# Two gated layers with a mixture of experts: the last 256 tokens through all experts, the rest dispatched

## The chip, the cores and the metric

The kernel runs on one core of a Trainium2 chip. The metric is the device time of one launch in microseconds, the median of several runs. Engines: TensorE (PE in the profile; PEld its weight loads), VectorE (DVE), ScalarE (ACT), GpSimd (POOL), and SyncE (SP), which issues transfers.

## What is computed

The input x has 4 sequences of 512 tokens, 128 wide. Two layers each add a gated cross-attention and a gated feed-forward part; the second feed-forward part is what the change is about. The reference of it, cut:

```python
logits = normed @ router_w.T; probs = softmax(logits)
top_v, top_i = top_k(probs, 2)
gates = softmax(top_v)
comb = sum(one_hot(top_i, 8) * gates[..., None], axis=1)
for e in range(8):
    y = swiglu(normed, gate_up_w[e], down_w[e])      # 128 -> 2 x 384 -> 128
    out = out + comb[:, e, None] * y
out = out + swiglu(normed, shared_gate_up_w, shared_down_w)   # 128 -> 2 x 128 -> 128
x = x + tanh(g_ffn[1]) * out
```

## The kernel before

All 2048 tokens stay in SBUF as 16 tiles of 128 tokens (NT = 16, T = 4 tiles to a sequence, B = 4 sequences). Each engine has its own instruction stream, and the streams meet in semaphores alone. For the second layer's attention and routing, `skewed` (L97) turns a table of stages with slots (C_PE, C_ACT, C_DVE, C_POOL) into each engine's order: stage at slot plus tile number, sorted. Attention runs tile by tile; its last VectorE stage `add` (L999 to L1008) adds to x and takes the statistics. The layer norm, the transposes (`turn`), router logits, the choice of two experts (`route`, L1026 to L1042), the rank of each token in its expert (`rank`) and the slot in HBM (`slots`, L1044 to L1059) are done for a sequence of four tiles at a time. GpSimd then scatters each tile's rows twice, once per chosen expert, into the HBM tensor `dispatched_rows` (L806): 32 indirect transfers.

VectorE computes from the counts which 256-row tile belongs to which expert (L1063 to L1089). TILES = 23 is the number of tiles that suffices for any routing. SyncE waits for all scatters, then loads one tile after another into a ring of four (L486). Per tile, called a step here, TensorE transposes the rows (`turn`, L1486, 4 instructions), multiplies by gate and up weights of the tile's expert, whose number it reads into a register (`gate_up`: 18 matmuls, 256 wide, weights and rows each as high and low fp16 halves), and by the down weights (`down`: 18 matmuls, 128 wide). ScalarE copies the transposed rows (L698), applies silu (L707) and makes the high half (L703); VectorE multiplies (L1127, the product of the hidden layer), makes the low half (L1138) and takes the result out of PSUM (L1135); GpSimd scatters it back to `expert_rows` by token (L831, two transfers a step). TensorE's order in a step is turn(s + 2), gate_up(s + 1), down(s - 1).

The shared expert runs by sequence: 12 instructions of 128 columns and 6 of 512 on TensorE, silu (L688) and high half (L684) on ScalarE, product (L1107), low half (L1102) and addition to x (L1098) on VectorE. SH = 2: sequences 0 and 1 are done ahead of the steps, while rows are dispatched, sequences 2 and 3 behind them, while the last rows are on their way. Last, SyncE loads all expert rows (L491, L494), VectorE scales and adds them for three sequences (L1153, L1161, L1162), ScalarE and GpSimd for the fourth (L717, L841), and SyncE stores x (L500, L504).

Of the kernel before, what the change touches and what calls it, by code (L numbers as in the profile page):

```python
# [14 lines left out]
ds = bass.ds  # L15
# [18 lines left out]
REG = B * S + TP  # L34
TILES = (2 * B * S + E * (TP - 1)) // TP
# [17 lines left out]
SH = 2  # L53
# [31 lines left out]
C_FIRST = 3  # L85

# [10 lines left out]
def skewed(n, every, at):  # L97


    return [(stage, i) for _, i, stage in sorted((every * i + slot, i, stage) for stage, slot in at.items() for i in range(n))]  # L100


def build(nc, x_in, ctx_in, mask_in, gx_in, gf_in, wq0_in, wkv0_in, wr0_in, wv0_in, wo0_in, wk1_in,
# [8 lines left out]
    with ExitStack() as ctx:  # L112
# [124 lines left out]
        gate = sb("gates", [P, NT, 2])  # L237
        ef = sb("expert_of", [P, T, 2])
# [201 lines left out]
        def _(eng):  # L440
# [39 lines left out]
            eng.wait_ge(sent, 16 * 2 * NT)  # L480
# [9 lines left out]
            for b in (0, B - 1, *range(1, B - 2)):  # L490
                eng.dma_start(yk[:, b * T:(b + 1) * T, :], ytok_v[:, b * T:(b + 1) * T, :]).then_inc(x_loaded[b], 16)  # L491
            for t in range(T):
                n = (B - 2) * T + t
                eng.dma_start(yk[:, n:n + 1, :], ytok_v[:, n:n + 1, :]).then_inc(rows_loaded[t], 16)  # L494
            for b in (*range(B - 2), B - 1):
                if b < B - 1:
                    eng.wait_ge(sum_done, b + 1)
                else:
                    eng.wait_ge(last_added, 2)
                eng.dma_start(out_v[:, b * T:(b + 1) * T, :], x[:, b * T:(b + 1) * T, :]).then_inc(stored, 16)  # L500
            for t in range(T):
                n = (B - 2) * T + t
                eng.wait_ge(sum_done, B - 2 + t + 1)
                eng.dma_start(out_v[:, n:n + 1, :], x[:, n:n + 1, :]).then_inc(stored, 16)  # L504
            eng.wait_ge(stored, 16 * (B - 1 + T))

        @block.scalar
        def _(act):
# [7 lines left out]
            def normalise(b, ready, done):  # L516

                act.wait_ge(ready, b + 1)
                for t in range(b * T, (b + 1) * T):
# [112 lines left out]
            for stage, t in skewed(NT, C_EVERY, C_ACT):  # L632
                b = t // T
# [11 lines left out]
                elif stage == "norm2" and t % T == T - 1:  # L645
                    normalise(b, ffn_rstd, ffn_normed)
# [15 lines left out]
                elif stage == "high" and t % T == T - 1:  # L662
                    act.wait_ge(ffn_affine, b + 1)
                    act.activation(pay[:, b * T:(b + 1) * T, 0:D // 2].bitcast(F16), xh[:, b * T:(b + 1) * T, :],
                                   ACT.Copy).then_inc(ffn_high, 1)
                elif stage == "turn_out" and t % T == T - 1:
                    for h in range(2):
                        act.wait_ge(ffn_turned, 2 * b + h + 1)
                        act.activation(ntt[:, h, b * S:(b + 1) * S], bank[6 + h][:, :], ACT.Copy).then_inc(ffn_turned_out, 1)
                elif stage == "exp_logits" and t % T == T - 1:  # L670
                    act.wait_ge(route_shifted, b + 1)
                    act.activation(prob[:, b * T:(b + 1) * T, :], prob[:, b * T:(b + 1) * T, :], ACT.Exp,
                                   scale=1.0 / WS).then_inc(route_exp, 1)
# [6 lines left out]
            def shared_act(b0, b1):  # L680
                for b in range(b0, b1 + 1):
                    if b > b0:
# [940 lines left out]
```

## Time and profile before

| What | us |
|---|---|
| median of 3 runs | 325.78 (325.61 to 328.27) |
| span of the profiled execution | 340.8 |
| busy: PE, DVE, ACT, POOL | 262.2, 223.2, 192.8, 156.2 |

The span runs from the first to the last instruction of one execution under the hardware profiler; no time of its own beyond the span is given for it. The page divides the span into 40 slices of 8.52 us. The chain follows the last instruction back to what released it, and so on. The ends of matmuls are modelled; "issue" is time in which an engine waited for nothing that the profile shows, "remote" and "another core or an unknown queue" are waits whose releaser it doesn't show.

### The profile page before, as it was taken

How to read it: one execution, taken by the hardware profiler on the slowest of the kernel's cores; microseconds unless marked ns; L12 is line 12 of the kernel's file. 1: busy time of each engine (PE TensorE's matmuls, PEld its weight loads, DVE VectorE, ACT ScalarE, POOL GpSimd, SP SyncE). 2: the span in 40 equal slices, each digit the busy share in tenths (PEclk: the TensorE clock that was granted, in tenths of full speed). 3: DMA queues.
4: the chain of work that ended last, by engine and by line, in shares of the span. 5: the costliest groups of instructions: out<-in, count | busy, mean ns of one | idle time of the engine just before them, and what ended most of it. 6: DMA issues, size and time to landing. Idle time of an engine off the chain costs nothing.

```text
span 340.8 us, 7125 instructions
## 1 busy us (share of the span) xinstructions
PE 262.2 (77%) x2207; PEld 190.8 (56%) x2207; DVE 223.2 (65%) x687; ACT 192.8 (57%) x454; POOL 156.2 (46%) x208
## 2 busy tenths in 40 slices
PE   7788986978998869999887326129999999998610
PEld 3553433555775546868566212116988888886310
DVE  4386198848877557889997466332756567576366
ACT  3764899875676689768654242024745554655230
POOL 2514395035426285340147577700356565575611
PEclk9799998999999999999995556557999999999765
DMA  7780003003299999950000111131222122210083
GB/s 199 233 343 5 3 0 123 2 1 124 95 179 176 179 167 190 187 78 3 2 32 32 34 39 55 53 73 34 58 78 71 51 62 79 66 37 27 5 260 110
DMA packets 37795, 30.24 MB, mean 89 GB/s; under 512 B 3312, under 2 KB 35442, under 8 KB 37120
## 3 DMA queue, kind: packets, MB, share of 16 engines
q1 hardware_dynamic: 35120, 25.38, 34.8%
q0 software_dynamic: 2496, 4.26, 3.8%
q8 instruction: 20, 0.33, 0.4%
q10 hardware_dynamic: 144, 0.15, 0.2%
q14 instruction: 15, 0.12, 0.1%
HBM read 14.68 MB, written 16.00 MB: 90 GB/s over the span
## 4 chain that ended last, share of the span: by engine, by line
PE 41%; DVE 25%; issue 9%; ACT 8%; another core or an unknown queue 6%; DMA 4%; POOL 4%; SPq 1%; POOLq 0%; DVEq 0%; ACTq 0%
PE bank L1168 35%; POOL expert_rows L831 2%; DMA region_q<-expert_rows 2%; DVE region_k L898 2%; DMA wr<-in 2%; DVE region_x L1127 2%; DVE top L897 2%; PE bank L1486 2%; DVE bn_raw L856 1%; ACT x_hat L520 1%; DVE x L1153 1%; ACT region_k L703 1%; DVE nm L985 1%; DVE region_k L987 1%
## 5 line engine op out<-in xcount | busy, mean ns | idle before, releaser
L1168 PE MATMUL bank<-w_high,region_k 128*128 (+1 forms) x308 | 35.3, 228 | 23.0 <-DVE region_k L1102 17.8
L1168 PE MATMUL bank<-w_scaled,w_high 128*128 128x256 f16 x276 | 48.3, 279 | 1.2 <-ACT w_scaled L698 1.0
L1168 PEld LDWEIGHTS bank<-w_high,region_k 128*128 128x128 f16 x308 | 26.9, 101 | 28.2 <-DVE region_k L1102 19.3
L831 POOL DMA_INDIRECT expert_rows<-region_k,slot_dest x24 | 26.3, 1098 | 34.4 <-DVE region_k L1135 25.5
L806 POOL DMA_INDIRECT dispatched_rows<-region_t,slot x32 | 32.0, 1000 | 17.3 <-issue 9.2
L1168 PE MATMUL bank<-w_scaled,w_low 128*128 128x256 f16 x138 | 38.5, 279 | 0.0
L1138 DVE TENSOR_TENSOR region_k<-region_x,region_k 128x768 f16<-128x768 f32 x23 | 22.0, 958 | 23.1 <-ACT region_k L703 21.1
L698 ACT ACTIVATE w_scaled<-bank 128x512 f16<-128x512 f16 x23 | 13.7, 597 | 36.4 <-remote 22.9
L1168 PE MATMUL bank<-filler 128*128 128x512 f16 x94 | 27.9, 417 | 4.0 <-DVE region_k L898 2.4
L831 POOL DMA_INDIRECT expert_rows<-region_x,slot_dest x22 | 22.9, 1040 | 17.1 <-issue 9.0
L1168 PE MATMUL bank<-w_low,region_k 128*128 (+1 forms) x154 | 30.3, 226 | 0.0
L1168 PEld LDWEIGHTS bank<-w_scaled,w_high 128*128 x276 | 26.3, 100 | 5.5 <-issue 2.2
L754 POOL TENSOR_TENSOR w_low<-w_scaled,w_high 128x512 f16<-128x512 f32 (+1 forms) x23 | 26.2, 1154 | 5.5 <-ACT w_high L532 5.3
L1127 DVE SCALAR_TENSOR_TENSOR region_x<-bank,region_w 128x768 f32<-128x768 f32 x23 | 21.9, 951 | 6.6 <-ACT region_w L707 6.2
L743 POOL TENSOR_SCALAR minus_mean_rstd<-mean_var 128x4 f32<-128x4 f32 x16 | 3.1, 192 | 49.0 <-DVE mean_var L859 30.1
L520 ACT ACTIVATE x_hat<-x,minus_mean_rstd,rstd 128x128 f32<-128x128 f32 x48 | 19.7, 481 | 5.0 <-POOL minus_mean_rstd L746 5.0
L703 ACT ACTIVATE region_k<-region_x 128x768 f16<-128x768 f32 x23 | 19.2, 837 | 4.1 <-DVE region_x L1127 4.1
L1168 PEld LDWEIGHTS bank<-v_blocks,region_k 128*128 128x128 f32 x128 | 17.2, 208 | 3.3 <-ACT region_k L654 2.1
L1168 PE MATMUL bank<-v_blocks,region_k 128*128 128x36 f32 x128 | 18.2, 291 | 0.9 <-DVE region_x L996 0.7
L707 ACT ACTIVATE region_w<-bank 128x768 f32<-128x768 f32 x23 | 18.4, 802 | 0.0
L789 POOL TENSOR_TENSOR region_w<-region_k,rope_b 128x128 f32<-128x128 f32 x16 | 7.4, 463 | 23.6 <-DVE rope_b L943 19.5
L1168 PEld LDWEIGHTS bank<-filler 128*128 128x128 f16 x94 | 8.9, 107 | 15.6 <-DVE region_k L898 5.1
(240 smaller groups left out, 712.8 us busy)
## 6 DMA issues: line engine op xcount, KB each, us to landing
dispatched_rows<-pad_rows SPq DMA_DIRECT2D x8, 1179.0 KB, 20.6
w_scaled<-in SPq DMA_DIRECT2D x5, 1024.0 KB, 8.7
w_scaled<-dispatched_rows SPq DMA_DIRECT2D x23, 131.0 KB
region_q<-expert_rows SPq DMA_DIRECT2D x3, 512.0 KB, 5.2
x<-in SPq DMA_DIRECT2D x4, 256.0 KB, 4.1
region_w<-in SPq DMA_DIRECT2D x2, 512.0 KB, 7.3
out<-x SPq DMA_DIRECT2D x3, 256.0 KB, 2.8
w_scaled<-in SPq DMA_DIRECT2D x1, 704.0 KB, 4.1
```

The costliest lines, as they stand in the source:

```text
L520: last = act.activation(xh[:, t, :], x[:, t, :], ACT.Identity, bias=nmr[:, t:t + 1], scale=rstd[:, t:t + 1])
L698: act.activation(xdt[:, v, :], xt_ps, ACT.Copy).then_inc(rows_turned_out, 1)
L703: act.activation(hsplit[:, v, 0:HB], hid[:, v, :], ACT.Copy).then_inc(hidden_high, 1)
L707: act.activation(sil[:, 1 - v, :], gu_ps[1 - v][:, 0:HB], ACT.Silu, scale=1.0 / WS).then_inc(silu_done, 1)
L754: pool.tensor_tensor(wl[:, c], wf[:, r], wh[:, c], ALU.subtract).then_inc(w_low_done, 1)
L789: pool.tensor_tensor(qk[:, q, :, 0:NROT], rpa[:, q, :, :], rpb[:, q, :, :], ALU.add).then_inc(rope_done, 1)
L806: pool.indirect_dma_start(disp, bass.IndirectOffsetOnAxis(slot[:, b * T + t, c:c + 1].bitcast(U32), 0), pay[:, b * T + t, :], None).then_i ...
L831: pool.indirect_dma_start(ytok, bass.IndirectOffsetOnAxis(dst[:, n, h:h + 1].bitcast(U32), 0), yv[n % 4][:, h * D:(h + 1) * D], None, boun ...
L897: link(dve.max(top8[:, :], src))
L1127: dve.scalar_tensor_tensor(hid[:, v, :], gu_ps[v][:, HB:2 * HB], 1.0 / WS, sil[:, v, :], ALU.mult, ALU.mult).then_inc(hidden_done, 1)
L1138: dve.tensor_tensor(hsplit[:, v, HB:2 * HB], hid[:, v, :], hsplit[:, v, 0:HB], ALU.subtract).then_inc(hidden_low, 1)
L1168: return pe.matmul(o, l, r, start=start, stop=stop)
```

## The change

Tokens of the last two tiles (14 and 15) are dispatched no more. They go through all eight experts in SBUF, one step of 256 tokens for each expert (dense step), with static weight addresses, and VectorE adds each expert's result to x by the token's share of it, which is zero for six of eight. Room for dispatched tokens shrinks to 14 tiles: 28 scatters, TILES = 21. The order of steps is three dense ones, 21 of rows, five dense ones. Routing goes in groups of 4, 4, 4, 2 and 2 tiles; the last has no ranks and slots. Tables C_PE_AT, C_ACT_AT, C_DVE_AT and C_POOL_AT move single stages of the last groups. The shared expert is done whole ahead of the steps, after the fourth group's slots, and VectorE's placing of tiles, packing of windows and gates stand between its sequences. The sums of expert rows stand on VectorE between and behind the last steps (eight tiles), on ScalarE and GpSimd behind them (six tiles in two groups). The core of the diff:

```diff
+DT = TP // P
+NS = NT - DT
+REG = NS * P + TP
+TILES = (2 * NS * P + E * (TP - 1)) // TP
-SH = 2
+GROUPS = ((0, 4), (4, 8), (8, 12), (12, NS), (NS, NT))
+SPARSE = len(GROUPS) - 1
+TURN_BANK = ((6, 7), (6, 7), (6, 7), (0, 1), (4, 5))
+DENSE_FIRST = 3
+STEPS = [("dense", e) for e in range(DENSE_FIRST)] + [("rows", n) for n in range(TILES)] + [("dense", e) for e in range(DENSE_FIRST, E)]
...
+C_DVE_AT = {("affine", 13): 20.8, ("shift_logits", 11): 20.9, ("low", 13): 21.0, ("route", 11): 21.4, ("slots", 11): 21.6,
+            ("shift_logits", 13): 21.8, ("affine", 15): 22.0, ("low", 15): 22.1, ("route", 13): 22.2, ("shift_logits", 15): 22.4,
+            ("route", 15): 22.5, ("slots", 13): 22.9}
+C_POOL_AT = {("rstd2", 13): 19.4, ("rstd2", 15): 21.5, ("send2", 7): 21.6, ("send", 11): 21.7, ("send2", 11): 21.8, ("send", 13): 21.9}
...
-            eng.wait_ge(sent, 16 * 2 * NT)
+            eng.wait_ge(sent, 16 * 2 * NS)
...
+            for g in (2, 0, 3, 1):
+                n = slice(*GROUPS[g])
+                eng.dma_start(yk[:, n, :], ytok_v[:, n, :]).then_inc(x_loaded[g], 16)
+            for g, ready, count in ((0, sum_done, 1), (2, last_added, 2), (1, sum_done, 2), (3, last_added, 4),
+                                    (SPARSE, rows_ready, len(STEPS))):
...
@@ ScalarE @@
-            shared_act(0, SH)
-            for s in range(-2, TILES):
+            for b in range(B + 1):
...
+            for s in range(-2, len(STEPS)):
...
+                if ahead[0] == "rows" and late:
+                    rows_out_of(s + 2)
-            shared_act(SH, B)
+            for g in (2, 3):
+                act.wait_ge(x_loaded[g], 32)
...
@@ GpSimd @@
+            for k, (g, c) in enumerate(((2, 0), (2, 1), (3, 0), (3, 1))):
...
+                pool.tensor_tensor(x[:, n, :], x[:, n, :], yk[:, n, c * D:(c + 1) * D], ALU.add).then_inc(last_added, 1)
...
@@ VectorE @@
+            tiles_counted()
+            between = {1: tiles_placed, 2: windows_packed, 3: gates_of_all}
+            for b in range(B + 2):
+                if b in between:
+                    between[b]()
...
+            for s in range(len(STEPS) + 2):
...
+                        for u in range(DT):
+                            last = dve.scalar_tensor_tensor(x[:, NS + u, :], bank[7][:, u * D:(u + 1) * D], comb[:, u, n:n + 1],
+                                                            x[:, NS + u, :], ALU.mult, ALU.add)
...
+                if s == len(STEPS) - 1:
+                    sum_rows(0)
+                elif s == len(STEPS):
+                    sum_rows(1)
...
@@ TensorE @@
             pe.wait_ge(w_low_done, CHUNKS)
-            shared_pe(0, SH)
+            pe.wait_ge(slots_ready, SPARSE)
+            pe.wait_ge(route_shifted, len(GROUPS))
+            for b in range(B + 1):
...
+                else:
+                    w = [[v[:, n, i * P:(i + 1) * P] for v in gu_w] for i in range(NF)]
+                    xa, xb = (ntt[:, h, NS * P:NT * P] for h in range(2))
...
+                late = s == first - 1
+                if late:
+                    down(s - 1, None)
+                    pe.wait_ge(tiles, 2)
+                    load_window(0)
+                    e = experts()
+                    load_window(1)
+                    turn(0)
...
-            pe.wait_ge(hidden_done, TILES)
-            shared_pe(SH, B)
```

## Rows read from the trace of the kernel before

**Rows 1.** Head of the page: span, granted clock in 40 slices, chain by engine.
```profile
span 340.8 us, 7125 instructions
...
PEclk9799998999999999999995556557999999999765
...
PE 41%; DVE 25%; issue 9%; ACT 8%; another core or an unknown queue 6%; DMA 4%; POOL 4%; SPq 1%; POOLq 0%; DVEq 0%; ACTq 0%
```

**Rows 2.** Chain in order of time, 186 to 252 us: start, us, what.
```profile
188.01 4.24 another core or an unknown queue
...
219.37 5.60 another core or an unknown queue
...
230.09 4.02 PE bank L1168 x18
```

**Rows 3.** Timeline of the middle: start, us, engine, line, what, [idle before <- releaser].
```profile
194.15 0.38 DVE L1007 BATCH_NORM_AGGREGATE mean_var<-bn_raw 128x2 f32<-128x6 f32 x4
...
217.29 0.69 DVE L1107 SCALAR_TENSOR_TENSOR region_w<-bank,region_w 128x512 f32<-128x512 f32 x1 [2.38 <-remote]
...
196.64 1.10 POOL L806 DMA_INDIRECT dispatched_rows<-region_t,slot  x1 [0.16 <-issue]
...
221.15 0.96 POOL L806 DMA_INDIRECT dispatched_rows<-region_t,slot  x1 [0.30 <-issue]
...
206.46 1.01 PE L1168 MATMUL bank<-region_p,w_high 128*128 128x512 f16 x2
...
223.66 70.50 SPq L486 DMA_DIRECT2D w_scaled<-dispatched_rows  x23
```

**Rows 4.** Timeline of VectorE in the steps: products of hidden layers.
```profile
235.90 0.96 DVE L1127 SCALAR_TENSOR_TENSOR region_x<-bank,region_w 128x768 f32<-128x768 f32 x1 [6.18 <-ACT region_w L707]
...
252.02 0.95 DVE L1127 SCALAR_TENSOR_TENSOR region_x<-bank,region_w 128x768 f32<-128x768 f32 x1
...
312.47 0.95 DVE L1127 SCALAR_TENSOR_TENSOR region_x<-bank,region_w 128x768 f32<-128x768 f32 x1
```

**Rows 5.** Chain in order of time, 252 to 312 us.
```profile
255.38 2.98 PE bank L1168 x36
258.37 0.22 PE bank L1486 x4
```

**Rows 6.** Timeline of VectorE: attention, placing, shared expert, gates.
```profile
171.76 0.34 DVE L1000 SCALAR_TENSOR_TENSOR x<-bank,tanh_gates,x 128x128 f32<-128x128 f32 x1
...
211.61 0.42 DVE L1072 TENSOR_TENSOR region_x<-c,tiles_upto 128x256 f32<-128x256 f32 x1
...
214.74 0.17 DVE L1089 CAST tile_pack_i<-tile_pack 128x6 int32<-128x6 f32 x1
...
218.68 0.69 DVE L1102 TENSOR_TENSOR region_k<-region_w,region_k 128x512 f16<-128x512 f32 x1 [0.70 <-ACT region_k L684]
...
225.68 0.74 DVE L1098 SCALAR_TENSOR_TENSOR x<-bank,tanh_gate_ws,x 128x512 f32<-128x512 f32 x1
...
319.67 0.34 DVE L1142 TENSOR_SCALAR gate_den<-gate_exp 128x16 f32<-128x16 f32 x1
...
320.48 0.23 DVE L1145 SCALAR_TENSOR_TENSOR gates<-gate_exp,tanh_gates,gate_den 128x16 f32<-128x16 f32 x1
```

**Rows 7.** Timeline of the tail: VectorE, GpSimd and SyncE.
```profile
314.33 0.96 DVE L1138 TENSOR_TENSOR region_k<-region_x,region_k 128x768 f16<-128x768 f32 x1 [0.58 <-ACT region_k L703]
...
328.32 2.31 DVE L1153 SCALAR_TENSOR_TENSOR x<-region_q,gates,x 128x128 f32<-128x128 f32 x8 [0.59 <-DMA region_q<-expert_rows]
331.41 4.26 DVE L1153 SCALAR_TENSOR_TENSOR x<-region_q,gates,x 128x128 f32<-128x128 f32 x8 [0.77 <-DMA region_q<-expert_rows]
...
337.93 0.35 DVE L1162 SCALAR_TENSOR_TENSOR x<-region_q,gates,x 128x128 f32<-128x128 f32 x1
...
331.30 2.79 POOL L841 TENSOR_TENSOR x<-x,region_q 128x512 f32<-128x512 f32 x2 [8.44 <-ACT region_q L717]
...
324.14 1.47 SPq L491 DMA_DIRECT2D region_q<-expert_rows  x3
```

More of the change, by code:

```diff
@@ L693, in _, with rows_out_of @@
+            def rows_out_of(s):
+                act.wait_ge(rows_turned, STEPS[s][1] + 1)
+                wait(act, up_made, s - 1)
+                act.activation(xdt[:, s % 2, :], xt_ps, ACT.Copy).then_inc(rows_turned_out, 1)
+            for s in range(-2, len(STEPS)):
                 v = s % 2
-                if s + 2 < TILES:
-                    act.wait_ge(rows_turned, s + 3)
-                    wait(act, up_made, s + 1)
-                    act.activation(xdt[:, v, :], xt_ps, ACT.Copy).then_inc(rows_turned_out, 1)
+                ahead = STEPS[s + 2] if s + 2 < len(STEPS) else ("", 0)
+                late = ahead[1] < 2
+                if ahead[0] == "rows" and not late:
+                    rows_out_of(s + 2)
@@ new lines, in windows_packed @@
+            def windows_packed():
+                for h in range(2):
+                    last = dve.tensor_scalar(tw[:, :, 4 * h:4 * h + 4],
+                                             te[:, 4 * h:4 * h + 4 * ROUNDS].rearrange("p (i j) -> p i j", j=4),
+                                             float(E - 1), None, ALU.min)
+                link(last)
+                link(dve.tensor_tensor(tw[:, :, :], tw[:, :, :],
+                                       c32[:, C_P8:C_P8 + 8].rearrange("p (a j) -> p a j", a=1).to_broadcast((P, ROUNDS, 8)),
+                                       ALU.mult))
+                link(dve.tensor_reduce(tpack[:, :], tw[:, :, :], AX.X, ALU.add))
+                dve.tensor_copy(te_i[:, :], tpack[:, :]).then_inc(tiles, 1)
@@ L1502, in gate_up, with down @@
                 last.then_inc(up_made, 1)
-            def down(n, expert):
-                w = [[v[:, ds(expert, 1), i * D:(i + 1) * D].rearrange("p e n -> p (e n)") for v in dn_w] for i in range(FC)]
-                pe.wait_ge(hidden_low, n + 1)
-                wait(pe, rows_ready, n)
+            def down(s, expert):
+                kind, n = STEPS[s]
+                if kind == "rows":
+                    w = [[v[:, ds(expert, 1), i * D:(i + 1) * D].rearrange("p e n -> p (e n)") for v in dn_w] for i in range(FC)]
+                else:
+                    w = [[v[:, n, i * D:(i + 1) * D] for v in dn_w] for i in range(FC)]
+                pe.wait_ge(hidden_low, s + 1)
+                wait(pe, rows_ready, s)
                 for h in range(2):
```

540 lines of the change are left out of this document (277 added, 263 removed).

## Prediction

> **What bounds the kernel now.** I read the head of the page and its chain first. The span is 340.8 us; TensorE has 41% of the chain, and "another core or an unknown queue" 6%, which is 20.4 us [rows 1]. The reader is to see that this is one core with no other, so these are waits on something the profile doesn't record at its place. The median of the three timed runs is 325.78 us, 15.0 us under the span. I make the sum on the profiled times first and then say what of it holds in a timed run.
>
> The chain in order of time [rows 2] puts the largest unknown waits between 188 and 225: 4.24 and 5.60 us. In that stretch GpSimd scatters token rows without a pause [rows 3]: 20 scatters from 196.64 to 221.15, one each 1.29 us. TensorE has started the shared expert's first matmuls at 206.46, but VectorE's first product of them starts at 217.29, its wait of 2.38 us put down to "remote". So TensorE's signals seem to arrive late while GpSimd scatters; I call them late signals. The row loads begin at 223.66, the first expert tile's products at 230.09 at half clock (4.02 us for 18 matmuls [rows 2]), and the first hidden product on VectorE starts at 235.90 [rows 4]. From the last layer-norm statistics (194.15 + 0.38 = 194.5) that is 41.4 us, the **middle**.
>
> Then come 23 steps. Their products start at 235.90, 252.02 and 312.47 [rows 4]: 22 intervals take 76.6 us; the last 17 take 60.45, 3.56 each. At the best, one step is 2.98 us for 36 matmuls and 0.22 us for the four transposes [rows 5], 3.2 us: TensorE bounds the **steps**. From 312.47 to 340.8 are 28.3 us of **tail**: second half of the shared expert, the load of expert rows, the sums, the store. The three add up: 194.5 + 41.4 + 76.6 + 28.3 = 340.8.
>
> **The change, part by part.** *Count of steps.* 1792 dispatched tokens need (3584 + 2040) / 256 = 21 row steps instead of 23, and 256 tokens through 8 experts are 8 dense steps: 29 steps, 28 intervals. A dense step has no transposes, no register arithmetic for weights, no scatter, so nothing to signal late: 2.98 us [rows 5], I take 3.05. VectorE doesn't bound it: its product and low half stand at 0.95 and 0.96 us [rows 4, 7], and two accumulations out of PSUM at 0.35 each [rows 6]. The three steps to the first row tile: 3 x 3.05 = 9.2 and, since turning tile 0 sits alone between two steps, one turn, ScalarE's copy and two register loads, 1.4 us. Then 20 intervals at 3.56 and 5 at 3.05: 71.2 + 15.3. Sum 97.1 against 76.6: **+20.5**. Without late signals a row interval would be 3.25 (3.2 and a trifle): 90.9; before, four of the 22 intervals were catching up after the slow start, about 2.75 each, the others 3.25: 69.5. So **+21.4** there.
>
> *Middle.* Routing comes out in groups of 4, 4, 4, 2, 2 tiles. The last group is half as long (norm, affine, turn), but there are five groups, and VectorE has all of them in order; TensorE now waits for the fourth group's slots before it starts the shared expert. I cost that at nothing (206.5 as before): the shorter group pays for the added one. Bounds: -2 and +2 us. Scatters fall from 32 to 28; of the 20 after 196.6, 16 are left, so they end at 217.3 instead of 222.4, and nothing on TensorE waits for them: shared expert and three dense steps lie between. If that cover went, the price would be the 5 us of the dispatch. The shared expert is now done whole, with VectorE also placing tiles, packing windows and making gates between its parts. From its first product: 4 x (0.69 product + 0.69 low half [rows 3, 6]) + 3 x 0.75 additions, placing and packing 3.3 us (211.61 to 214.91), gates 1.04 us for four instructions (319.67 to 320.71) and about as much again for five small new ones [rows 6]: 13.2; with links and the last down-projection 15. The first dense tile can then start at full clock, its product 2.5 us later (1.3 us of gate matmuls, a 0.8 us activation, two signals). With late signals as profiled the first product stays at 217.3: 217.3 + 15 + 2.5 = 234.8, against 235.9: **-1.1**. Without late signals the product follows the first block's 2.6 us of cold matmuls, at 209.1, and the first hidden product is at 226.6; before, the scatters would still have held the load until 223.7 [rows 3], and landing, turn and copy the start until about 227.2 (an estimate, 3.5 us), 2.9 us earlier than now: 233.0. **-6.4**.
>
> *Tail.* The shared half is gone; the last row tile is five steps ahead of the end, 15 us, which covers its scatter and the load of all rows (issued from 324.14, and VectorE released for the second group at 331.41 [rows 7]). From the last hidden product: low half ends after 2.8 us (312.47 to 314.33 + 0.96 [rows 4, 7]), then VectorE in order: eight sums, accumulation of the last but one step, eight sums, accumulation of the last, then the store. Eight sums took 2.31 us once and 4.26 us beside GpSimd's additions (2.79 us for two) [rows 7]: I take 3 each. 2.8 + 3 + 0.6 + 3 + 0.6, and 2.5 from VectorE's last instruction to the end (337.93 + 0.35 to 340.8): 12.5 against 28.3, **-15.8**. Without late signals the old tail would be about 1 us shorter: -14.8.
>
> Here a page's rule speaks against the change. The rows show eight sums at 2.31 us alone, at 4.26 beside GpSimd. The Trainium skill, "SBUF — State Buffer", on the shared port pair, says that a VectorE instruction with two SBUF inputs and a GpSimd instruction that reads SBUF hold an exclusive lock, the loser blocked for the whole instruction. By that rule the trace agrees, and the four new GpSimd additions (some 4.1 us) would lie in full between the 16 sums: 8.7 instead of 6 us, a tail 2.7 us longer.
>
> *Before the middle.* One more norm group stands ahead of the last tile's attention and one group of scatters starts later: -1 to +1, taken as nothing.
>
> **The sum.** With late signals as in the profile: -1.1 + 20.5 - 15.8 = +3.6. Without them: -6.4 + 21.4 - 14.8 = **+0.2**. Which holds in a timed run? Taking late signals off the old kernel gives 2.5 (the chain's 4.24 at 188, part of which is work) + 2.9 + 7.1 + 1 = 13.5 us, and the timed runs are 15.0 us shorter than the span. So I take it that most of the lateness belongs to the profiled execution, and the second sum: 340.8 - 15.0 + 0.2 = **326.0 us**, where the profiled execution would show about 344.
>
> **Rivals.** *Level* (the forecast), 0.37, with its own range 323 to 329: the trade of 6 extra steps for the tail and the dispatch. *Faster*, 0.33: VectorE's new work in the shared stage falls into gaps where it waits anyway (its share of 15 us goes to its instructions' 13.2 and the routing's shorter group saves the 2 us of its bound), and the sums run at 2.31 (-1.4): -1.8 - 2 - 1.4 = -5.2, 321.0 us. For it: in the old order VectorE waited 2.38 us [rows 3] just where new pieces now stand; against: the added instructions are linked one after another. *Slower*, 0.30: late signals are there in timed runs as well. Place: the shared stage. TensorE is idle between blocks, so the clock is at half when dense tile 0 starts, as it was at 230.09 (4.02 us, against 2.0 as two thirds of the 2.98 in [rows 5]), price 2.0; with +3.6 that is +5.6, 331.4 us. It decides from the point where the first shared product starts later than about 213. The clock line stands at 5 in these slices [rows 1], which speaks for it; the 15.0 us between span and runs speaks against. *The change doesn't do what it says* (dense steps still paced by loads): no load stands ahead of a dense step, so I give it nothing.
>
> **Range and chances.** The ends: faster case and a little of the routing's bound, 318.5; slower case, 332. About 1% is what a measurement of this kernel can tell from no change. Below 322.5: 0.33; between: 0.37; above 329.0: 0.30.
>
> **What would show it.** Right: 29 products of hidden layers, dense intervals near 3.05 us and row intervals near 3.5 in the profile; the last product 12 to 13 us ahead of the end; first hidden product about 233 to 236 in the profile; no row tile waiting for its load. Wrong: dense intervals over 3.3; a tail over 15 (lock); first hidden product ahead of 230 or after 238; a gap of more than 2 us where dense turns into row steps; last attention addition moved by more than 1 us from 193.4.

## The result, and the profile after

| | before | after |
|---|---|---|
| median of the runs, us | 327.02 (4 runs, 325.61 to 330.66) | 332.88 (4 runs, 329.6 to 333.96) |
| ratio, 95% interval | | 1.0146 [1.0096, 1.0197] |
| profiled execution | | time 331.9, span 330.1 |

The change makes the kernel about 1.5% slower: the ratio, taken from the fast runs of both kernels, makes it 4.8 us, the medians in the table lie 5.9 us apart. Repeated in later rounds (run e11 below) the ratio is 1.0176 [1.0107, 1.0244]. The forecast was 326.0 us, no change, and its range ended at 332.0. Against the 325.78 us from which the forecast started, a ratio of 1.0146 is 330.5 us: inside the range, near its slower end, and in the part above 329.0 that had a chance of 0.30. (The median itself, 332.88, is 0.9 us past the end; the kernel before measured 1.2 us more in these rounds as well.)

The head of the page after, its clock line and its chain, against [rows 1]:

```profile
span 330.1 us, 7523 instructions
...
PEclk9999998999999999999987555958699999999995
...
PE 36%; DVE 27%; issue 13%; POOL 12%; ACT 6%; DMA 3%; SPq 1%; POOLq 0%; DVEq 0%; ACTq 0%
```

The unknown queue's 6% are gone, and a profiled run is only 1.8 us longer than its span. So the profile of before was the odd one, an execution with late signals, and a clean one of the same kernel is needed for a comparison stage by stage. It was taken as the first experiment:

> The kernel before, unchanged, profiled once more. The first profile of it had a span 15 us longer than its timed runs, with TensorE's signals arriving late while GpSimd scattered token rows. Theory (the lateness belonged to that one execution): span 324 to 327 us, no waits put down to an unknown queue or 'remote' above 2 us, first hidden product of tile 0 at 227 to 231 us, row intervals near 3.2 us, tail 27 to 28 us. Rival (the lateness is a property of the old order, which has 32 scatters and tile 0's products waiting behind them, and every profile of it shows it): span near 340 us, unknown waits of 4 to 6 us between 188 and 225 us, first hidden product at 235 to 236 us.

Span 326.1 us, time 327.95. Theory right: no wait in this profile is put down to an unknown queue. In the timelines of its TensorE and VectorE (start, us, engine, line, what, [idle before <- releaser]) the three marks that answer to [rows 3, 4, 7] are the first turn after 8.25 us of waiting for the dispatched rows, the first hidden product, and the last product with the sums behind it:

```profile
220.89 0.61 PE L1486 MATMUL bank<-c,w_scaled 128*128 128x128 f16 x4 [8.25 <-DMA w_scaled<-dispatched_rows]
```

```profile
228.31 0.96 DVE L1127 SCALAR_TENSOR_TENSOR region_x<-bank,region_w 128x768 f32<-128x768 f32 x1 [6.28 <-ACT region_w L707]
```

```profile
298.03 0.96 DVE L1127 SCALAR_TENSOR_TENSOR region_x<-bank,region_w 128x768 f32<-128x768 f32 x1
...
313.69 2.31 DVE L1153 SCALAR_TENSOR_TENSOR x<-region_q,gates,x 128x128 f32<-128x128 f32 x8 [3.02 <-DMA region_q<-expert_rows]
```

After, the timeline of VectorE has the hidden products of the three dense steps and of the first two row tiles like this:

```profile
222.04 0.96 DVE L1180 SCALAR_TENSOR_TENSOR region_x<-bank,region_w 128x768 f32<-128x768 f32 x1 [3.19 <-PE bank L1211]
...
224.78 0.95 DVE L1180 SCALAR_TENSOR_TENSOR region_x<-bank,region_w 128x768 f32<-128x768 f32 x1
...
227.65 0.95 DVE L1180 SCALAR_TENSOR_TENSOR region_x<-bank,region_w 128x768 f32<-128x768 f32 x1
...
236.57 0.96 DVE L1180 SCALAR_TENSOR_TENSOR region_x<-bank,region_w 128x768 f32<-128x768 f32 x1 [2.33 <-ACT region_w L727]
...
240.27 0.96 DVE L1180 SCALAR_TENSOR_TENSOR region_x<-bank,region_w 128x768 f32<-128x768 f32 x1
```

The reader is to see 2.74 and 2.87 us between dense products, and then 8.92 us to the first row tile's. Once the row steps run they are 3.19 us apart, dense steps at the end 2.97. The tail of the kernel after, VectorE and then GpSimd:

```profile
315.57 0.96 DVE L1180 SCALAR_TENSOR_TENSOR region_x<-bank,region_w 128x768 f32<-128x768 f32 x1
...
318.47 5.18 DVE L1167 SCALAR_TENSOR_TENSOR x<-region_q,gates,x 128x128 f32<-128x128 f32 x8
...
324.09 2.30 DVE L1167 SCALAR_TENSOR_TENSOR x<-region_q,gates,x 128x128 f32<-128x128 f32 x8
326.43 0.61 DVE L1194 SCALAR_TENSOR_TENSOR x<-bank,dense_share,x 128x128 f32<-128x128 f32 x2
```

```profile
318.73 4.51 POOL L861 TENSOR_TENSOR x<-x,region_q 128x512 f32<-128x512 f32 x4 [7.09 <-ACT region_q L736]
```

"Before the middle" ends with the last layer-norm statistics, 188.5 us in the clean profile of before and 189.8 after, where the last group has two tiles only:

```profile
188.14 0.38 DVE L1007 BATCH_NORM_AGGREGATE mean_var<-bn_raw 128x2 f32<-128x6 f32 x4
```

```profile
189.56 0.25 DVE L1028 BATCH_NORM_AGGREGATE mean_var<-bn_raw 128x2 f32<-128x6 f32 x2
```

With these the ledger of the stages is:

| stage, us | forecast without late signals | clean before | after | measured |
|---|---|---|---|---|
| before the middle | 0 | 188.5 | 189.8 | +1.3 |
| middle, to the first hidden product | -6.4 | 39.8 | 32.2 | -7.6 |
| steps, first to last product | +21.4 | 69.7 | 93.5 | +23.8 |
| tail | -14.8 | 28.1 | 14.5 | -13.5 |
| sum | +0.2 | 326.1 | 330.1 | +4.0 |

### The profile page after: what moved, and what is told of

Read it like the earlier page. It is cut to its first block, busy times and chain, and to the rows that moved or that the text cites. A ratio compares the mean times of both kernels' runs of the same rounds, so it can differ in the third digit from the quotient of the medians.

```text
span 330.1 us, 7523 instructions
## 1 busy us (share of the span) xinstructions
PE 275.3 (83%) x2406; PEld 206.1 (62%) x2406; DVE 236.2 (72%) x715; ACT 205.2 (62%) x472; POOL 159.3 (48%) x206
## 4 chain that ended last, share of the span: by engine, by line
PE 36%; DVE 27%; issue 13%; POOL 12%; ACT 6%; DMA 3%; SPq 1%; POOLq 0%; DVEq 0%; ACTq 0%
PE bank L1211 31%; POOL expert_rows L851 11%; DVE region_k L918 2%; DVE top L917 2%; DMA region_q<-expert_rows 2%; DVE x L1167 1%; DVE bn_raw L876 1%; DMA wq<-in 1%; DVE region_x L1180 1%; PE bank L1435 1%; DVE nm L1006 1%; DVE region_k L1008 1%; DVE x L908 1%; ACT x_hat L535 1%; DVE region_k L975 1%
## 5 line engine op out<-in xcount | busy, mean ns | idle before, releaser
L1211 PE MATMUL bank<-w_high,region_k 128*128 (+1 forms) x380 | 39.7, 227 | 14.4 <-DVE x L1194 8.9
L1199 DVE TENSOR_TENSOR region_k<-region_x,region_k 128x768 f16<-128x768 f32 x29 | 27.8, 958 | 26.6 <-ACT region_k L723 26.6
L851 POOL DMA_INDIRECT expert_rows<-region_k,slot_dest x22 | 27.1, 1232 | 39.4 <-DVE region_k L1190 32.1
L1211 PE MATMUL bank<-w_scaled,w_high 128*128 128x256 f16 x252 | 44.1, 279 | 0.9 <-ACT w_scaled L709 0.9
L1211 PEld LDWEIGHTS bank<-w_high,region_k 128*128 128x128 f16 x380 | 32.0, 102 | 16.8 <-issue 9.3
L825 POOL DMA_INDIRECT dispatched_rows<-region_t,slot x28 | 28.6, 1021 | 16.4 <-issue 8.3
L1211 PE MATMUL bank<-w_low,region_k 128*128 (+1 forms) x190 | 35.7, 227 | 0.0
L1180 DVE SCALAR_TENSOR_TENSOR region_x<-bank,region_w 128x768 f32<-128x768 f32 x29 | 27.6, 953 | 6.4 <-PE bank L1211 3.2
L723 ACT ACTIVATE region_k<-region_x 128x768 f16<-128x768 f32 x29 | 24.3, 837 | 10.0 <-DVE region_x L1180 10.0
L727 ACT ACTIVATE region_w<-bank 128x768 f32<-128x768 f32 x29 | 23.5, 810 | 9.3 <-PE bank L1211 9.3
L851 POOL DMA_INDIRECT expert_rows<-region_x,slot_dest x20 | 25.3, 1266 | 6.1 <-issue 6.1
L709 ACT ACTIVATE w_scaled<-bank 128x512 f16<-128x512 f16 x21 | 12.5, 597 | 24.9 <-PE bank L1535 24.9
L1211 PE MATMUL bank<-region_p,w_high 128*128 128x256 f16 (+1 forms) x112 | 24.7, 323 | 3.4 <-DVE slot L1082 3.4
L1211 PEld LDWEIGHTS bank<-w_low,region_k 128*128 128x128 f16 x190 | 19.3, 102 | 0.3
```

The costliest lines, as they stand in the source:

```text
L709: act.activation(xdt[:, s % 2, :], xt_ps, ACT.Copy).then_inc(rows_turned_out, 1)
L723: act.activation(hsplit[:, v, 0:HB], hid[:, v, :], ACT.Copy).then_inc(hidden_high, 1)
L727: act.activation(sil[:, 1 - v, :], gu_ps[1 - v][:, 0:HB], ACT.Silu, scale=1.0 / WS).then_inc(silu_done, 1)
L825: pool.indirect_dma_start(disp, bass.IndirectOffsetOnAxis(slot[:, t, c:c + 1].bitcast(U32), 0), pay[:, t, :], None).then_inc(sent, 16)
L851: pool.indirect_dma_start(ytok, bass.IndirectOffsetOnAxis(dst[:, n, h:h + 1].bitcast(U32), 0), yv[n % 4][:, h * D:(h + 1) * D], None, boun ...
L1180: dve.scalar_tensor_tensor(hid[:, v, :], gu_ps[v][:, HB:2 * HB], 1.0 / WS, sil[:, v, :], ALU.mult, ALU.mult).then_inc(hidden_done, 1)
```

## The experiments

The questions are where the missing 4 us are (the turn from dense to row steps, the tail, the clock), and what the trade of more steps for the tail is really made of. Ratios are to the kernel before, run in the same rounds.

### The turn from dense to row steps

The chain of the kernel after in order of time (start, us, what) shows the 8.92 us, and the windows (stretch, length, busy time and count of each engine, granted clock, DMA) the clock beside it:

```profile
227.73 0.87 DVE region_x L1180
228.60 0.53 DVE x L1194 x2
...
229.26 2.06 PE bank L1211 x18
231.32 0.44 PE bank L1535 x4
...
231.78 0.61 ACT w_scaled L709
...
232.64 3.83 PE bank L1211 x18
236.47 0.24 PE bank L1535 x4
```

```profile
216.00:222.00 6.00, 5.41 (x32) 4.23 (x33) 1.28 (x2) 0.81 (x1) 0.00 (x0) 0.50 0.37 92
222.00:229.00 7.00, 5.18 (x54) 4.48 (x52) 5.14 (x8) 3.08 (x4) 0.00 (x0) 0.97 0.00 0
229.00:236.00 7.00, 5.85 (x38) 4.59 (x39) 1.20 (x3) 1.92 (x3) 0.00 (x0) 0.52 0.07 19
236.00:321.00 85.00, 80.68 (x1002) 74.84 (x999) 62.78 (x106) 55.41 (x84) 54.56 (x44) 1.00 0.25 71
```

Of the five busy times the first is TensorE's, and the number before the last two is the granted clock. The first dense tile of the middle runs at 0.50 of full speed (the lower of the two levels, 1.2 GHz), the three dense steps at 0.97, the turn at 0.52, everything behind at 1.00 (2.4 GHz). In the chain stand, one after another, the product of step 2, VectorE's additions of step 0 (L1194), down of step 1 that waited for them, the lone turn, ScalarE's copy, and only then gate-up of tile 0. At half clock TensorE's three pieces take 2.06, 0.44 and 3.83 us. At full clock the first two take 1.16 and 0.32 (run e11), and a tile's gate-up 2.0 (two thirds of a step's 2.97). So of the 6.05 us by which this interval exceeds a dense one, the clock has about 2.9 and the order of the work the rest.

**Run e1: both tiles turned in the ordinary place.** ScalarE's late copy goes in the same way.

```diff
-                late = s == first - 1
-                if late:
-                    down(s - 1, None)
+                if s == first - 2:
                     pe.wait_ge(tiles, 2)
                     load_window(0)
                     e = experts()
                     load_window(1)
-                    turn(0)
...
-                if ahead[0] == "rows" and ahead[1] > 0 and not late:
+                if ahead[0] == "rows":
                     turn(ahead[1])
...
-                if late:
-                    turn(ahead[1])
-                elif s > 0:
+                if s > 0:
                     down(s - 1, expert_of(s - 1))
```

> The changed kernel with one difference: the first two dispatched tiles are turned in the ordinary place (two steps ahead of use, before the next tile's gate and up matmuls), on TensorE and on ScalarE, instead of turning tile 0 alone between down of step 1 and gate-up of step 3. Theory (the turn from dense to dispatched steps costs 5.7 us over a dense interval because down of step 1 is moved ahead, waits for VectorE's additions of step 0, and TensorE's clock falls to half): the gap from the third to the fourth hidden product falls from 8.9 to about 3.5 us, the clock stays at full through it, the run is 4 to 5.5 us faster than the changed kernel (327.5 to 329). Rival A (the row tiles' loads are not ready, and the late turn hid that): the gap moves ahead of the first or second product, gain under 1.5 us. Rival B (the clock would fall there anyway, because of the shared stage's gaps): gap 5 to 6 us, gain about 3.

Measured: 326.48 us, ratio 0.9949 [0.9916, 0.9982], span 323.5. VectorE's products across the turn, and the clock there:

```profile
228.65 0.95 DVE L1177 SCALAR_TENSOR_TENSOR region_x<-bank,region_w 128x768 f32<-128x768 f32 x1
...
231.52 0.95 DVE L1177 SCALAR_TENSOR_TENSOR region_x<-bank,region_w 128x768 f32<-128x768 f32 x1
...
234.26 0.95 DVE L1177 SCALAR_TENSOR_TENSOR region_x<-bank,region_w 128x768 f32<-128x768 f32 x1
```

```profile
222.00:229.00 7.00, 7.00 (x79) 6.42 (x78) 4.14 (x6) 4.87 (x7) 0.00 (x0) 1.00 0.00 0
229.00:236.00 7.00, 6.83 (x86) 6.16 (x84) 6.20 (x14) 4.79 (x7) 0.00 (x0) 1.00 0.25 61
```

The third, fourth and fifth intervals are 2.87, 2.74 and 2.86 us where the kernel after had 8.92, 3.70 and 3.27: 15.89 against 8.47, **7.4 us**. The clock is full. The gain is larger than the theory's 4 to 5.5, because the fourth and fifth intervals were lengthened as well. The first product stands 32.2 and 32.3 us after the statistics and the first two intervals stay at 2.74 and 2.87, so the loads were not what the late turn waited for, and rival A falls; with the full clock rival B falls too. More than the whole loss of the change is here: with this one part put right it is half a per cent faster than the kernel before.

**Run e5: only the moved down-projection put back.**

```diff
                 if late:
-                    down(s - 1, None)
                     pe.wait_ge(tiles, 2)
...
-                if late:
-                    turn(ahead[1])
-                elif s > 0:
+                if s > 0:
                     down(s - 1, expert_of(s - 1))
+                if late:
+                    turn(ahead[1])
```

> The changed kernel with only the moved down-projection put back: TensorE does turn of tile 0, gate-up of step 3, then down of step 1, then turn of tile 1; the turn of tile 0 still stands alone, with ScalarE's copy in the open. In the changed kernel the third to fifth intervals of hidden products are 8.92, 3.70 and 3.27 us; with both tiles turned in the ordinary place they were 2.87, 2.74 and 2.86. Theory A (most of it comes from down of step 1 in front: it waits 2.1 us for VectorE's additions of step 0, and those idle stretches bring the half clock): the third interval is 4.0 to 5.0 us, the clock stays full from 224 to 240 us, the time is 3.5 to 5 us under the changed kernel's (0.999 to 1.004 of the kernel before). Theory B (the lone turn, its copy and the register loads are the cost, and the clock falls for it all the same): third interval 6.5 to 8 us, half clock within 229 to 237 us, gain under 2 us.

Measured: 326.77 us, ratio 0.9959 [0.9907, 1.0012]. VectorE's products, the first two rows steps 2 and 3:

```profile
227.45 0.95 DVE L1180 SCALAR_TENSOR_TENSOR region_x<-bank,region_w 128x768 f32<-128x768 f32 x1
...
230.32 0.95 DVE L1180 SCALAR_TENSOR_TENSOR region_x<-bank,region_w 128x768 f32<-128x768 f32 x1
...
234.80 0.96 DVE L1180 SCALAR_TENSOR_TENSOR region_x<-bank,region_w 128x768 f32<-128x768 f32 x1
```

Intervals 2.87, 4.48 and 3.28 us, together 10.63, and the clock stays at 1.00 from 224 to 236. So of the 7.4 us the moved down-projection makes 5.3, the fall of the clock that came with it included, and the turns without cover 2.2. Theory A holds, with a gain above the 3.5 to 5 us that it named (6.1 us by the ratios). The cost of the turns shows up one interval later than expected, at tile 1. The 2.2 us stand in the profiles alone: the ratios of this run and of e1, 0.9959 and 0.9949, are too close to tell them apart.

**Run e11: the changed kernel again.**

> The changed kernel itself, unchanged, on the same chip and in the same rounds as the others. Theory: again 1.010 to 1.020 of the kernel before, third to fifth intervals of hidden products 8.9 (7.6 to 9), 3.7 and 3.3 us, half clock within 229 to 237 us, first sums 5.1 to 5.3 us. Rival (the loss at the turn was an accident of that profile): third interval under 5 us, ratio below 1.005.

Measured: 334.88 us, ratio 1.0176 [1.0107, 1.0244], third to fifth intervals 7.63, 3.74 and 3.28. Theory right, except that the half clock lies at 235 to 239 us instead of within 229 to 237: here the clock was full until about 235, so that of the three pieces only tile 0's gate-up ran at half (3.51 us), and the gap was still 7.6. That is 4.8 us over a dense interval, of which the clock has 1.5 and waiting the rest; the earlier fall in the first profile added 1.3. TensorE's timeline shows its three waits, and VectorE's the products they delay:

```profile
233.50 0.22 PE L1211 MATMUL bank<-w_high,region_k 128*128 128x128 f16 x1 [2.58 <-DVE x L1194]
...
235.89 0.61 PE L1211 MATMUL bank<-w_scaled,w_high 128*128 128x256 f16 x2 [0.92 <-ACT w_scaled L709]
...
240.41 0.38 PE L1535 MATMUL bank<-c,w_scaled 128*128 128x128 f16 x4 [0.78 <-ACT w_scaled L709]
```

```profile
231.88 0.95 DVE L1180 SCALAR_TENSOR_TENSOR region_x<-bank,region_w 128x768 f32<-128x768 f32 x1
...
239.51 0.96 DVE L1180 SCALAR_TENSOR_TENSOR region_x<-bank,region_w 128x768 f32<-128x768 f32 x1 [2.05 <-ACT region_w L727]
...
243.25 0.96 DVE L1180 SCALAR_TENSOR_TENSOR region_x<-bank,region_w 128x768 f32<-128x768 f32 x1
```

The first wait, 2.58 us, is that of the moved down-projection for VectorE's additions of step 0; the second is for ScalarE's copy of tile 0. The third makes the next interval, 3.74 us: tile 1 too is turned directly ahead of its use, so TensorE waits for ScalarE's copy of it (239.66 to 240.26 us) before tile 1's gate-up can start at 240.85. The high half of step 2 is late on ScalarE as well, behind the copy of tile 0, but the down-projection that needs it stands behind tile 1's gate-up and does not wait for it.

### The tail

**Run e2: GpSimd's four last additions left out** (the 768 tokens of routing groups 2 and 3 lack their expert rows; the expectation's 1024 is a slip).

```diff
-                pool.tensor_tensor(x[:, n, :], x[:, n, :], yk[:, n, c * D:(c + 1) * D], ALU.add).then_inc(last_added, 1)
+                pool.memset(ve[:, k:k + 1], 0.0).then_inc(last_added, 1)
```

> The changed kernel with GpSimd's four last additions (1024 tokens' expert rows) left out, a small memset in each place. Theory (the additions hold VectorE out of SBUF, 5.18 us for the first eight sums where they take 2.31 alone): both groups of eight sums take 2.3 us, the last down-projection starts 2.9 us sooner, last hidden product to the end 11 to 11.8 us instead of 14.5, total about 3 us less. Rival (the sums are slow because they wait for rows just loaded, or because TensorE and ScalarE are busy beside them): the first eight sums stay at 4 to 5.2 us and the time changes by less than 1 us.

Measured: 330.38 us, ratio 1.0046 [0.9998, 1.0095], against 1.0146 and 1.0176 for the changed kernel. VectorE's timeline:

```profile
315.33 0.96 DVE L1180 SCALAR_TENSOR_TENSOR region_x<-bank,region_w 128x768 f32<-128x768 f32 x1
...
318.10 2.31 DVE L1167 SCALAR_TENSOR_TENSOR x<-region_q,gates,x 128x128 f32<-128x128 f32 x8
...
321.25 2.31 DVE L1167 SCALAR_TENSOR_TENSOR x<-region_q,gates,x 128x128 f32<-128x128 f32 x8 [0.32 <-DMA region_q<-expert_rows]
```

Both groups of eight sums take 2.31 us; beside GpSimd's additions the first took 5.18. The tail is 327.2 - 315.3 = 11.9 us instead of 14.5. Theory right. The Trainium skill, "SBUF — State Buffer", on the shared port pair (section "SBUF: two separate sides"), says that a GpSimd instruction that reads SBUF and a VectorE instruction with two SBUF inputs exclude one another for a whole instruction. The trace agrees in kind: VectorE lost 2.87 us beside 4.51 us of GpSimd's work, less than the whole of it.

**Run e4: the kernel before with the whole shared expert first.**

```diff
-SH = 2
+SH = 4
...
                         act.wait_ge(sh_hidden, b)
+                        wait(act, sh_down, b - 2)
                         act.activation(hsp[:, (b - 1) % 2, 0:S], hs[:, 2 + (b - 1) % 2, :], ACT.Copy).then_inc(sh_high, 1)
```

> The kernel before with one part of the change alone: all four blocks of the shared expert are done ahead of the first dispatched tile (nothing of the dense steps, the routing groups of four, 23 row steps as before). Theory (before, the dispatch of the last rows covers two blocks of the shared expert only in part, the other two lie bare in the tail): first hidden product 4 to 6 us later than in the kernel before, the tail 8 to 10 us shorter, so 3 to 5 us faster than the kernel before (321.5 to 323.5). Rival (the dispatch was no cover, the shared blocks cost the same in front as behind and the half clock makes them dearer): within 1.5 us of the kernel before or slower.

Measured: 328.69 us, ratio 1.0027 [0.9982, 1.0072]. The time is what the rival said and its reason is as wrong as the theory's. VectorE's timeline:

```profile
299.67 0.96 DVE L1128 SCALAR_TENSOR_TENSOR region_x<-bank,region_w 128x768 f32<-128x768 f32 x1
...
315.39 2.31 DVE L1154 SCALAR_TENSOR_TENSOR x<-region_q,gates,x 128x128 f32<-128x128 f32 x8 [9.24 <-DMA region_q<-expert_rows]
```

The tail is 327.8 - 299.7 = 28.1 us, exactly as long as with half the shared expert in it, and VectorE waits 9.24 us for the expert rows. In front, the middle grew from 39.8 to 40.7 us, and the steps behind it shrank from 69.7 to 68.2. So the second half of the shared expert was never bare in the tail: it lay beside the last scatters (GpSimd's last ends at 308.1 in the clean profile of before) and the load of the rows. Moved to the front it is nearly hidden again, by the dispatch.

**Run e3: the last two dense steps left out**, on e1 (the last 256 tokens lack what experts 6 and 7 give them).

```diff
-STEPS = [...] + [("dense", e) for e in range(DENSE_FIRST, E)]
+STEPS = [...] + [("dense", e) for e in range(DENSE_FIRST, E - 2)]
```

> The kernel with both first tiles turned in the ordinary place, with the last two dense steps left out (the last 256 tokens lack what experts 6 and 7 give them). 27 steps instead of 29, three of them behind the dispatched tiles. Theory (the steps behind lie over the scatter and the load of the expert rows, which set the end, so they cost next to nothing where they stand): the last hidden product comes 5.9 us sooner, but VectorE then waits 5 to 6 us for the rows, the tail is 19 to 20.5 us, total within 1 us of the kernel with all 29 steps. Rival (each step costs its 2.97 us wherever it stands): tail 14.4 as before, total 5.9 us less, 317.5 us span.

Measured: 325.52 us, ratio 0.9943 [0.9901, 0.9986], where e1 with all 29 steps has 0.9949.

```profile
303.81 0.96 DVE L1177 SCALAR_TENSOR_TENSOR region_x<-bank,region_w 128x768 f32<-128x768 f32 x1
...
312.48 5.30 DVE L1164 SCALAR_TENSOR_TENSOR x<-region_q,gates,x 128x128 f32<-128x128 f32 x8 [5.85 <-DMA region_q<-expert_rows]
```

The last product comes after 80.2 us of steps instead of 86.1, the tail is 20.4 instead of 14.4: nothing is left of the two steps. Theory right.

**Run e8: six dense steps first, two behind**, on e1 (DENSE_FIRST = 6).

> The kernel with both first tiles turned in the ordinary place, and six dense steps ahead of the dispatched tiles, two behind. It measures what the dense steps behind the last dispatched tile cover. In the kernel with three ahead the expert rows are loaded and landed 17.8 us after the last dispatched tile's hidden product, which is when the last dense step's low half ends. Theory (cover of 2.97 us a step, all of the five used): the last hidden product comes as early as before, then VectorE waits 8 to 9 us for the rows; last hidden product to the end 22 to 24 us instead of 14.4, total 8 to 9 us more. Rival (scatters and load were nearly done anyway): less than 4 us more.

Measured: 335.32 us in two runs, ratio 1.0238 [1.0095, 1.0382], tail 333.4 - 310.2 = 23.2 us:

```profile
310.15 0.96 DVE L1177 SCALAR_TENSOR_TENSOR region_x<-bank,region_w 128x768 f32<-128x768 f32 x1
...
321.69 5.31 DVE L1164 SCALAR_TENSOR_TENSOR x<-region_q,gates,x 128x128 f32<-128x128 f32 x8 [8.71 <-DMA region_q<-expert_rows]
```

Theory right. VectorE waits 8.71 us for the rows, almost three steps at 2.97. With e3 this settles what the tail is: scatters, then a load, then the sums. The first sum starts 17.5 us (e8) and 17.6 us (e3) after the last row tile's product. Each dense step behind it is free up to five (17.7 us in e1, without a wait) and, by the next run, buys nothing beyond.

**Run e6: two dense steps first, six behind**, on e1 (DENSE_FIRST = 2).

> The kernel with both first tiles turned in the ordinary place, and two dense steps instead of three ahead of the dispatched tiles (six behind). Theory (the dispatch ends early enough for it, the first load lands near 218 us, and in the tail the loaded rows are ready when the last low half ends, so a sixth step of cover only lets ScalarE's gates and GpSimd's additions start 3 us sooner, beside the last dense steps where VectorE reads PSUM): last hidden product to the end 12 to 13 us instead of 14.4, first intervals unchanged at 2.7 to 2.9, time 1.5 to 2.5 us less than with three (324 to 325). Rival (the lock moves with the additions: GpSimd's four additions hold VectorE's low halves, and TensorE behind them, as long as they held the sums): last dense intervals 3.5 to 4 us instead of 2.97, total within 0.7 us of the one with three.

Measured: 326.72 us, ratio 0.997 [0.9918, 1.0021], tail 14.3 us, last intervals 2.97. Neither account was right. GpSimd's and ScalarE's timelines:

```profile
311.78 4.57 POOL L858 TENSOR_TENSOR x<-x,region_q 128x512 f32<-128x512 f32 x4 [10.06 <-ACT region_q L733]
```

```profile
310.36 3.60 ACT L733 ACTIVATE region_q<-region_q,gates 128x128 f32<-128x128 f32 x12
```

The rows were asked for 3.5 us sooner, but ScalarE's gates stand behind all of its step work in its order, start at 310.36 behind the last step's high half, and GpSimd's additions behind them. The cover of a sixth step reaches nobody. So two dense steps in front are enough for the dispatch: the first four intervals stay at 2.7 to 2.9.

### The clock in the middle

**Runs e7 and e9: throw-away matmuls in TensorE's waits of the shared stage**, on e1.

```diff
             pe.wait_ge(w_low_done, CHUNKS)
+            fillers(bank[5][:, :], 6)
             pe.wait_ge(slots_ready, SPARSE)
...
                     c = b - 1
+                    fillers(bank[7][:, :], (0, 9, 0, 7, 5)[b])
                     pe.wait_ge(sh_low, b)
```

> The kernel with both first tiles turned in the ordinary place, and throw-away 128x512 matmuls where TensorE waits in the shared expert's stage (6 ahead of it, 9, 7 and 5 ahead of the down-projections of blocks 0, 2 and 3). There TensorE ran at half clock for 200 to 204.3, 208 to 211.4 and 218 to 221.2 us. Theory (the half clock follows the waits and costs 3.5 to 5 us on the path to the first hidden product): the clock stays full from 204 us on, first hidden product 2 to 3.5 us sooner after the last layer-norm statistics (29 to 30.5 instead of 32.5 us), time 2 to 3.5 us less. Rival A (VectorE's chain of linked pieces sets the stage's pace, busy 1.7 to 1.9 of every 2 us there): clock full but the first hidden product less than 1 us sooner. Rival B (the fillers themselves stand in the way): later than without.

> The kernel with both first tiles turned in the ordinary place and throw-away matmuls in the waits of the shared stage, once more in more rounds, since the first time left a wide interval (0.970 to 1.006). There the first hidden product came 28.3 us after the last statistics instead of 32.5. Theory (4 us off the path, on top of what the order gave): ratio to the kernel before 0.980 to 0.986, 321.5 to 323.5 us, span 318 to 320. Rival (the first look was a lucky one, the gain stays within the scatter of the runs): 0.990 to 0.996, like the order alone.

Measured: e7 323.61 us, 0.9881 [0.9698, 1.0063]; e9 323.40 us, 0.9882 [0.9828, 0.9936]. The first hidden product came 28.4 and 28.6 us after the statistics instead of 32.3. Windows of e9:

```profile
206.00:212.00 6.00, 5.13 (x35) 2.41 (x33) 5.72 (x18) 2.22 (x4) 4.51 (x5) 1.00 0.18 58
216.00:222.00 6.00, 6.00 (x69) 5.49 (x68) 2.95 (x4) 3.88 (x6) 0.00 (x0) 1.00 0.27 68
```

The clock is 1.00 in both stretches. The gain is smaller than these two pairs of profiles say. In the eight profiles with the same middle and no fillers the first hidden product comes 30.6 to 32.7 us after the statistics, 31.7 in the mean, so the fillers are worth about 3 us there, and by the ratios 2.2 us (0.9949 to 0.9882). It does not lie between the shared blocks either: their products are as far apart as in the kernel after (3.57, 2.76 and 3.89 us), and VectorE is busy 5.72 of 6 us there, which speaks for rival A in this stretch. It lies ahead of the first block (its product 12.7 and 12.8 us after the statistics instead of 14.1) and behind the fourth (5.5 us to the first hidden product instead of 7.9, where the clock stood at 0.50). The ratio, 0.988, lies between the theory's and the rival's, and its interval reaches both. This is the fastest of all versions here, 1.2% under the kernel before.

**Run e10: fillers in the kernel before**, 26 of them between `pe.wait_ge(tiles, 2)` and the first `load_window(0)`.

> The kernel before with 26 throw-away 128x512 matmuls on TensorE between the shared expert's first half and the turn of tile 0, where TensorE waits from 213 to 221 us for the dispatched rows and then runs tile 0 and most of tile 1 at half clock (208 to 231 us in the clean profile). Theory (what the fillers gave the changed kernel is to be had in the old one too, so it is no merit of the change): clock full when tile 0 starts, first hidden product 1.5 to 2.5 us sooner than 228.3, the first interval 2.7 to 2.9 instead of 3.78, total 2.5 to 4 us under the kernel before (ratio 0.988 to 0.992). Rival (tile 0 waits for its load and ScalarE's copy, so the clock decides little): less than 1 us, ratio over 0.996.

Measured: 326.02 us, ratio 0.9933 [0.9886, 0.998]. Windows:

```profile
216.00:220.00 4.00, 4.00 (x20) 1.67 (x17) 0.00 (x0) 0.00 (x0) 1.54 (x2) 1.00 0.11 37
...
224.00:228.00 4.00, 3.22 (x34) 2.69 (x32) 1.08 (x2) 2.00 (x4) 0.00 (x0) 1.00 0.25 53
```

Clock full, first hidden product 37.5 us after the statistics instead of 39.8, first interval 2.74 instead of 3.78 and the whole of the steps 68.2 instead of 69.7. That is 2.3 + 1.5 = 3.8 us in the profile, where the fillers gave the changed kernel 3.7 against e1; in ratios 0.7% in either. The ratio lies between the theory's 0.988 to 0.992 and the rival's 0.996, and its interval reaches both; the profile, with its 3.8 us, speaks for the theory. So what the fillers gave is to be had without the change. Between e9 and e10 the ratios differ by half a per cent and their intervals overlap; that the mended change beats a mended kernel before is likely and not shown.

## Why the prediction held only at the edge of its range

"No change" was wrong, and that the range covers the result is luck: its slower end was built from late signals, and the timed runs do not show them.

**Most of the fault is one term.** It reads "since turning tile 0 sits alone between two steps, one turn, ScalarE's copy and two register loads, 1.4 us". The forecast gave 10.6 us from the first hidden product to the first row tile's; it is 14.5, and the next two intervals are 0.5 us over its 3.25. The step left out three things that stand in the diff: the down-projection moved ahead of the turn has to wait for VectorE's additions of the step before; tile 1 is turned late as well, so that its copy too stands bare in front of its gate-up; and TensorE, waiting in between, falls to half clock. Together 4.4 us over the forecast, and 7.4 over the ordinary order, which no step of the working had weighed as a yardstick.

**The tail** was forecast at 12.5 us and is 14.5. The term is the sums: 3 us each, of which the second took 2.30 and the first 5.18. The sentence on the page's rule had 8.7 us for them, the forecast 6, the trace 7.5. The value taken between the two rows was too low because all four of GpSimd's additions fall beside VectorE's first eight sums. The prediction also counted the shared half as going out of the tail; e4 shows that it lay beside the scatters and the load there. The load was in fact covered by the dense steps, as the prediction said.

**The middle** came out at 32.2 us after, where the working without late signals has 32.1, but by errors that cancel. "The first dense tile can then start at full clock" was wrong: from the fourth shared product to the first hidden one it took 7.9 us at 0.50 of the clock, and 5.5 at full clock (e7, e9, and e5 and e8, where the clock happened to be full). Against that, all from the first shared product on takes 15.7 us at full clock where the working has 17.5, and that product came 0.5 us earlier than in it. Before, the middle was 39.8 instead of 38.5; tile 0 ran at half clock all through, and with full clock it is 37.5 (e10).

**The steps** otherwise: row intervals 3.19 instead of 3.25, dense ones 2.97 instead of 3.05, which gave 1.8 us back. The old kernel's steps, 69.5 in the working, are 69.7. That "most of the lateness belongs to the profiled execution" was right for the kernel before. That of the changed kernel "the profiled execution would show about 344" was wrong, its span is 330.1: it was one unusual execution, not the act of profiling.

**Before the middle** the one pair of profiles differs by 1.3 us, but the same code scatters there: 188.5, 190.8 and 189.3 us in three clean profiles of the old stage, 188.7 to 193.6 in ten of the new. The means are 1.6 us apart. Whether the fifth norm group costs something was not tried alone and stays open.

**The rivals.** "Faster" has a slip in its sum (326.0 - 5.2 is 320.8, not 321.0), which changes nothing. "Slower" came near the size (331.4 us) and not by its mechanism. It wanted late signals and a first shared product after 213; that product was at 203.9. What it had right is the half clock at dense tile 0. Of the marks that were to show the forecast wrong, three came: the gap of more than 2 us where dense turns into row steps, the first hidden product ahead of 230, and the last attention addition at 188.9 instead of 193.4. The last two follow from the odd profile alone. The first is the cause of the loss; the prediction had named it and put no price on it, and it was worth a rival of its own.

## What to carry to other kernels

Where an edit takes a step out of a software pipeline's usual order, write out for each engine the queue behind the moved instruction, and cost the whole detour, at the slower clock: here one down-projection moved ahead cost 5.3 us with the half clock that it brought, though its own 18 matmuls take 2.06 even at half clock. Steps added behind a load that sets the end are free until they cover it (five here) and useless after, so count what each one covers before counting its length. And before a ledger is made from a profile, compare its span with the timed runs; if they are far apart, its stages are not the ones that run.

## What was not expected of the hardware

In one profiled execution of the kernel before, waits on VectorE and ScalarE of up to 5.7 us have no releaser that the profile shows, while GpSimd scattered rows, and the span was 14.7 us longer than in the second one (340.8 against 326.1). In none of the other profiles here has the chain a share put down to an unknown queue. The cause stays open.

GpSimd's two scatters a tile take 1.60 and 0.98 us with 0.30 after each, 3.18 us, and so keep level with TensorE's row step of 3.19. The chain of the page after passes through these scatters (POOL expert_rows L851, 11%), and the forecast did not cost them. That TensorE sets the pace is read from its own 2.97 + 0.22 us a step; whether GpSimd would hold a faster TensorE back is not shown.
